# A selective scan with experts behind it: all tokens scanned tile by tile, with the decays in shorter runs, and experts from step 34

**Profile.** One profiled execution on the slowest core, in us unless ns is written; L12 is line 12 of the kernel. 1 busy time (PEld: TensorE's weight loads), 2 busy tenths in 40 slices (PEclk: granted clock), 3 DMA queues, 4 the chain that ended last, 5 costly groups with the idle time before them and its releaser, 6 DMA issues.

```text
span 207.7 us, 3238 instructions; the slowest of 8 cores (203.9 to 207.7 us)
## 1 busy us (share of the span) xinstructions
PE 179.6 (86%) x1023; PEld 123.7 (60%) x1023; DVE 167.2 (80%) x321; ACT 102.2 (49%) x263; POOL 100.1 (48%) x94
## 2 busy tenths in 40 slices
PE   4895598858979999966989989996999699999990
PEld 1453343313354543643658867775887599999990
DVE  5469899999999899669799999999979965352323
ACT  2179596699429975404222233332213256666660
POOL 7308405867747577431545746792554563031001
PEclk9999955555555555585599999999599879999998
DMA  5002039120000068000000000000000000000000
GB/s 85 24 19 27 14 55 319 54 24 0 0 0 11 17 168 231 21 12 0 3 0 0 0 0 3 2 2 3 13 2 0 3 0 0 17 2 0 16 0 13
DMA packets 9465, 6.02 MB, mean 29 GB/s; under 512 B 2264, under 2 KB 8424, under 8 KB 9448
## 3 DMA queue, kind: packets, MB, share of 16 engines
q1 hardware_dynamic: 9448, 5.82, 11.4%
HBM read 4.96 MB, written 0.46 MB: 26 GB/s over the span
## 4 chain that ended last, share of the span: by engine, by line
PE 34%; DVE 21%; issue 12%; ACT 4%; DVEq 0%; POOLq 0%; POOL 0%; ACTq 0%
DVE state L1056 9%; PE h_bank L858 7%; PE drive L778 6%; PE y_bank L871 6%; DVE term L1072 5%; PE misc L820 5%; PE c_rows L797 3%; ACT decay L615 3%; PE drive L871 2%; PE drive L858 1%; DVE attn_shift L1094 1%; PE c_rows L858 1%; DVE ffn_acc L1143 1%; DVE gate_p L1116 1%; PE misc L838 1%
## 5 line engine op out<-in xcount | busy, mean ns | idle before, releaser
L528 POOL TENSOR_TENSOR y_acc<-y_acc,term 128x512 f32<-128x512 f32 x56 | 71.1, 1272 | 37.8 <-DVE term L1072 37.4
L1056 DVE TENSOR_TENSOR_SCAN state<-decay,drive 128x512 f32<-128x512 f32 x64 | 77.6, 1213 | 4.2 <-PE drive L778 3.4
L778 PE MATMUL drive<-b_spread,u_rows 128*128 128x128 bf16 x256 | 55.1, 406 | 9.6 <-DVE state L1056 5.9
L649 ACT ACTIVATE hidden<-h_bank,late 128x128 f32<-128x128 f32 x96 | 30.7, 364 | 50.4 <-PE h_bank L858 50.1
L615 ACT ACTIVATE decay<-delta,a_neg 128x252 f32<-128x252 f32 (+1 forms) x88 | 45.4, 591 | 9.1 <-DVE state L1056 7.4
L778 PEld LDWEIGHTS drive<-b_spread,u_rows 128*128 128x128 bf16 x256 | 33.8, 154 | 23.6 <-DVE state L1056 15.2
L1072 DVE TENSOR_TENSOR term<-state,c_rows 128x512 f32<-128x512 f32 x56 | 37.2, 664 | 0.0
L858 PE MATMUL h_bank<-z2T,w_up 128*128 128x128 f32 x192 | 34.8, 308 | 0.0
L797 PE MATMUL c_rows<-c_sb,chunk_rows 12*128 12x512 bf16 (+1 forms) x64 | 32.5, 507 | 1.2 <-DVE term L1072 1.2
L858 PEld LDWEIGHTS h_bank<-z2T,w_up 128*128 128x128 f32 x192 | 27.8, 208 | 5.5 <-issue 3.1
L871 PE MATMUL y_bank<-w_down,hidden 128*128 128x128 f32 x192 | 27.1, 287 | 1.2 <-DVE ffn_acc L1143 0.8
(11 more groups left out here) (153 smaller groups left out, 173.3 us busy)
## 6 DMA issues: line engine op xcount, KB each, us to landing
w_up<-in_W SPq DMA_DIRECT2D x1, 2048.0 KB
w_down<-in_W SPq DMA_DIRECT2D x8, 256.0 KB
b_spread<-b_rep SPq DMA_DIRECT2D x48, 8.0 KB
x_in<-in_x SPq DMA_DIRECT2D x2, 128.0 KB, 3.2
out<-z_tok SPq DMA_DIRECT2D x4, 64.0 KB, 1.6
c_parts_dram<-cb_part SPq DMA_DIRECT2D x2, 96.0 KB, 2.4
c_sb<-c_parts_dram SPq DMA_DIRECT2D x6, 32.0 KB
late<-in_late SPq DMA_DIRECT2D x1, 160.5 KB, 3.7
```

The lines of the kernel that those rows point to most:

```text
L528: nc.gpsimd.tensor_tensor(sums, sums, term[:, a % TERM_RING, :, :], ALU.add).then_inc(term_added, 1)
L649: nc.scalar.activation(hidden[:, unit % HIDDEN_RING, :], up_bank(unit)[:, 0:P], ACT.Gelu, bias=b_up[:, e, k:k + 1]).then_inc(hidden_ready, 1)
L778: last = nc.tensor.matmul(to[:, n, :, :], u_rows[:, h * HBLOCKS + q, :], b_spread[k][:, :, q, first:first + GROUP], start=True, stop=True)
L1056: nc.vector.tensor_tensor_scan(state[:, i % STATE_RING, :], decay[:, decay_slot(h, g), w, :, :].rearrange("p n t -> p (n t)"), drive[i % 2 ...
```

**Starting point.**

| | before |
|---|---|
| median of 3 runs | 209.43 us (207.69 to 210.67) |
| the profiled execution | 209.48 us |
| its span on the slowest core | 207.7 us (cores 203.9 to 207.7) |
| TensorE matmul busy | 179.6 us, 86% |
| VectorE busy | 167.2 us, 80% |
| ScalarE busy | 102.2 us, 49% |
| GpSimd busy | 100.1 us, 48% |
| granted TensorE clock, 45 to 90 us | 0.50 |
| granted TensorE clock, 105 to 135 us | 1.00 |
| the first and the last scan begin at | 24.3 and 162.7 us |

**Computes.**

```python
x = x + _layernorm(attn(_layernorm(x)))      # all on (8, 512, 128) f32; eps 1e-5
x = x + _layernorm(ffn(_layernorm(x)))

def attn(x):                                 # DIM 128, STATE 64, chunks of 64 tokens, DT_RANK 8
    xn = x * rsqrt(mean(x * x) + 1e-6) * norm_w
    delta_lo, Bs, Cs = split(einsum('bld,pd->blp', xn, x_proj_w), [8, 72])
    delta = softplus(einsum('blr,dr->bld', delta_lo, dt_proj_w) + dt_proj_b)
    A = -exp(A_log)                          # (128, 64)
    # in every chunk of 64 tokens, from h = 0:
    #   h = exp(dt[..., None] * A) * h + dt[..., None] * bt[:, None, :] * xt[..., None]
    #   y = einsum('mdn,mn->md', h, ct)
    return einsum('bld,od->blo', y + xn * D, out_proj_w)

def ffn(x):                                  # 8 experts, hidden 512, top 2
    gate = softmax(x @ w_gate.T)
    cw = one_hot(top_k(gate, 2)) * scores    # summed over the two
    h = gelu(einsum('td,edh->teh', x, W1) + b1)          # exact gelu
    y = einsum('teh,ehd->ted', h, W2) + b2
    return einsum('ted,te->td', y, cw)
```

**Change tried.** The groups that are scanned together are none now (`TOGETHER = (0, 0)`): each tile gets all its 8 groups in 16 steps, and the tiles are done at steps 15, 31, 47 and 63. The decays are made in 28 runs of 8 instructions: four over 128 tokens for tile 0, four over 256 tokens for tiles 0 and 1, four over 128 for tile 1, and eight over 128 for each of tiles 2 and 3. A run for tile 2 or 3 takes the slot of tile 0 or 1 once that scan is over. The first tile's copies (z2T, weights, bias) stand in ScalarE's queue behind 184, 208 and 216 of the 224 decays; its gate is in TensorE's queue at step 22. The tables that place the work on the steps are new; the units of the four tiles start at steps 34, 47, 62 and 80, tile 0 with a run of eight ups behind an `attend`, and beside the scans there are 9 units to four steps. The loads of `w_down` are issued earlier, as scratch data moves out of its place, and `z` is turned for both halves at once. Hunks that only rename, move a bank or add a semaphore are left out.

```diff
@@ -48,7 +48,7 @@
 TCHUNKS = P // CHUNK
 
 
-TOGETHER = (7, 4)
+TOGETHER = (0, 0)
 
 
 def scan_order():
@@ -67,19 +67,17 @@
 ADDS_BEFORE = [sum(g > 0 for _, g, _ in ORDER[:i]) for i in range(STEPS)]
 
 
-DECAY_SLOTS = GROUPS
-TWICE = 3
-
-
-def decay_slot(h, g):
-    if h == 0:
-        return g % TWICE
-    return g if g >= TWICE else (GROUPS + g) % TWICE
-
-
-def last_scan(h, g):
-
-    return max(i for i, step in enumerate(ORDER) if step[:2] == (h, g))
+def decay_runs():
+
+    half = GROUPS // 2
+    runs = [(0, 1, g) for g in range(half)]
+    runs += [(0, 2, g) for g in range(half, GROUPS)]
+    runs += [(1, 1, g) for g in range(half)]
+    return runs + [(j, 1, g) for j in range(HTILES, TILES) for g in range(GROUPS)]
+
+
+RUNS = decay_runs()
+RUN_OF = {(j + n, g): r for r, (j, many, g) in enumerate(RUNS) for n in range(many)}
 
 
 
...
@@ -201,11 +200,8 @@
         xnT = sb("xnT", [P, TOK])
 
         skipT = xnT
-        soft_pos = scratch[:, 0:TOK]
-        soft_abs = scratch[:, TOK:2 * TOK]
-
-        u_slots = scratch[:, 2 * TOK:4 * TOK].bitcast(BF16).rearrange("p (q s t) -> p q s t", s=SLOTS, t=BLOCK)
-        b_slots = scratch[:, 4 * TOK:6 * TOK].bitcast(BF16).rearrange("p (q s t) -> p q s t", s=SLOTS, t=BLOCK)
+        soft_pos = x_mid[:, :, :].rearrange("p j d -> p (j d)")
+        soft_abs = zn_tok[:, :, :].rearrange("p j d -> p (j d)")
         delta = sb("delta", [P, TOK])
         u = soft_abs
         u_rest = soft_pos
@@ -220,10 +216,14 @@
         b_rep = sb("b_rep", [P, HALVES, SPANS, HBLOCKS, SPAN], BF16)
         b_spread = [sb(f"b_spread{i}", [P, BLOCK, HBLOCKS, SPAN], BF16) for i in range(SPANS)]
         c_sb = sb("c_sb", [HALVES * C_ROWS, STATE, CHUNK], BF16)
-        decay = sb("decay", [P, DECAY_SLOTS, HCHUNKS, GROUP, CHUNK])
+        decay = sb("decay", [P, GROUPS, HCHUNKS, GROUP, CHUNK])
         state = sb("state", [P, STATE_RING, GROUP * CHUNK])
         term = sb("term", [P, TERM_RING, GROUP, CHUNK])
         y_acc = [sb(f"y_acc{h}", [P, GROUP, HTOK]) for h in range(HALVES)]
+
+        late_sums = y_acc[1][:, :, :].rearrange("p n t -> p (n t)")
+        u_slots = late_sums[:, 0:2 * TOK].bitcast(BF16).rearrange("p (q s t) -> p q s t", s=SLOTS, t=BLOCK)
+        b_slots = late_sums[:, 2 * TOK:4 * TOK].bitcast(BF16).rearrange("p (q s t) -> p q s t", s=SLOTS, t=BLOCK)
 
 
         warm = state[:, 0, :].bitcast(BF16)[:, 0:GROUP * CHUNK]
...
@@ -425,18 +426,16 @@
             sp.wait_ge(spread_zeroed_dve, 1)
             sp.wait_ge(b_rep_ready, 2)
             spread(0, 1)
-            sp.dma_start(b_down[:, :], b_down_in).then_inc(ffn_loaded, 16)
+            sp.dma_start(b_down[:, :], b_down_in).then_inc(b_down_loaded, 16)
             sp.dma_start(w_up[:, :, :], W1.rearrange("e p h -> p e h")).then_inc(ffn_loaded, 16)
             c_rows_of(1)
+
+            for e in range(EXPERTS):
+                sp.dma_start(w_down[:, e, :, :], W2[e].rearrange("(k p) d -> p k d", p=P)).then_inc(ffn_loaded, 16)
 
             sp.wait_ge(b_rep_ready, 4)
             sp.wait_ge(drive_shown, last_use(0, 0) + 1)
             spread(1, 0)
-
-            sp.wait_ge(u_turned, CHUNKS)
-
-            for e in range(EXPERTS):
-                sp.dma_start(w_down[:, e, :, :], W2[e].rearrange("(k p) d -> p k d", p=P)).then_inc(ffn_loaded, 16)
 
             sp.wait_ge(drive_shown, last_use(0, 1) + 1)
             spread(1, 1)
...
@@ -598,23 +597,21 @@
                 nc.scalar.copy(u_rows[:, first:first + CBLOCKS, :].rearrange("p q d -> p (q d)"),
                                h_bank[w % 2][:, :]).then_inc(u_rows_ready, 1)
 
-            def skip(h):
-                act.wait_ge(z_turned, h + 1)
-                nc.scalar.activation(skipT[:, toks(h)], (y_bank, misc)[h][:, 0:HTOK], ACT.Copy, scale=const["d_skip"]).then_inc(skip_ready, 1)
-
-            def decays(h, g, first=0, last=GROUP):
-
-                both = h == 0 and g >= TWICE
-                if first == 0 and h * GROUPS + g >= TWICE:
-
-                    act.wait_ge(scanned, last_scan(0, h * GROUPS + g - TWICE) + 1)
-                slot = decay_slot(h, g)
-                slots = slice(slot, g + 1, g - slot) if both else slice(slot, slot + 1)
-                steps = delta[:, :] if both else delta[:, toks(h)]
-                for n in range(first, last):
-                    nc.scalar.activation(decay[:, slots, :, n, 1:CHUNK],
-                                         steps.rearrange("p (h w t) -> p h w t", w=HCHUNKS, t=CHUNK)[:, :, :, 1:CHUNK],
-                                         ACT.Exp, scale=a_neg[:, g * GROUP + n:g * GROUP + n + 1]).then_inc(decay_ready, 1)
+            def skip():
+                act.wait_ge(z_turned, 1)
+                act.wait_ge(u_ready, 2)
+                nc.scalar.activation(skipT[:, :], y_bank[:, :], ACT.Copy, scale=const["d_skip"]).then_inc(skip_ready, 1)
+
+            def decays(r, n):
+
+                j, many, g = RUNS[r]
+                chunk = j % HTILES * TCHUNKS
+                if n == 0 and j >= HTILES:
+
+                    act.wait_ge(scanned, STEP_OF[0, g, chunk + TCHUNKS - 1] + 1)
+                nc.scalar.activation(decay[:, g, chunk:chunk + many * TCHUNKS, n, 1:CHUNK],
+                                     delta[:, j * P:(j + many) * P].rearrange("p (w t) -> p w t", t=CHUNK)[:, :, 1:CHUNK],
+                                     ACT.Exp, scale=a_neg[:, g * GROUP + n:g * GROUP + n + 1]).then_inc(decay_ready, 1)
 
             act.wait_ge(w_dt_shown, 1)
             nc.scalar.copy(w_dt[:, :], y_bank[:, 0:DIM]).then_inc(w_dt_ready, 1)
...
@@ -682,31 +679,31 @@
                     if d == U_ROWS_AFTER[1][w]:
                         u_rows_of(1, w)
                 if d == SKIP_AFTER:
-
-                    act.wait_ge(u_ready, 2)
-                    for h in range(HALVES):
-                        skip(h)
-                if d == TWICE * GROUP:
+                    skip()
+                if d == (len(RUNS) - HTILES * GROUPS) * GROUP:
 
                     act.wait_ge(delta_ready, 2)
                 if d == FIRST_Z2_AFTER:
                     turn_z2(0)
-                if d < (GROUPS + TWICE) * GROUP:
-                    h, g = divmod(d // GROUP, GROUPS)
-                    decays(h, g, d % GROUP, d % GROUP + 1)
+                if d == FIRST_WEIGHTS_AFTER:
+                    turn_weights(0)
+                if d == FIRST_BIAS_AFTER:
+                    start_acc(0)
+                if d < len(RUNS) * GROUP:
+                    decays(*divmod(d, GROUP))
             nc.scalar.preload_act_table_set("gelu_and_others")
             act.wait_ge(ffn_loaded, 16 * FFN_LOADS)
             for i in range(LAST):
-                for j in range(TILES):
-                    if i == Z2_AT[j] and j > 0:
+                for j in range(1, TILES):
+                    if i == Z2_AT[j]:
                         turn_z2(j)
                     if i == COMBINE_AT[j]:
                         turn_weights(j)
                     if i == BIAS_AT[j]:
                         start_acc(j)
-                for s in slots_at(i):
-                    if s < TILES * UNITS:
-                        gelu(s)
+                for j, s in slots_at(i):
+                    if s < UNITS:
+                        gelu(j * UNITS + s)
 
         @block.tensor
         def _(pe):
...
@@ -864,8 +863,8 @@
                 pe.wait_ge(hidden_ready, unit + 1)
                 if k == 0:
 
-                    wait_for(pe, expert_added, j * EXPERTS + e - (1 if j > HTILES or j == HTILES and e > 0 else 0))
-                    if j == HTILES and e == 1:
+                    wait_for(pe, expert_added, j * EXPERTS + e - (1 if j > FREE_TILE or j == FREE_TILE and e > 0 else 0))
+                    if j == FREE_TILE and e == 1:
 
                         pe.wait_ge(scanned, STEPS)
                 nc.tensor.matmul(experts_bank(j, e)[:, 0:DIM], hidden[:, unit % HIDDEN_RING, :], w_down[:, e, k, :],
...
@@ -928,13 +926,13 @@
                     if i == BIAS_AT[j]:
                         show_bias(j)
 
-                for s in slots_at(i):
-                    if s < TILES * UNITS:
-                        up(s)
-                for s in slots_at(i):
+                for j, s in slots_at(i):
+                    if s < UNITS:
+                        up(j * UNITS + s)
+                for j, s in slots_at(i):
                     if s in LAST_SLOTS:
                         for k in range(KT):
-                            down(LAST_SLOTS.index(s) * KT + k)
+                            down(j * UNITS + LAST_SLOTS.index(s) * KT + k)
 
         @block.vector
         def _(dve):
@@ -1047,14 +1045,14 @@
                 h, g, w = ORDER[i]
                 if w % TCHUNKS == 0:
 
-                    dve.wait_ge(decay_ready, GROUP * (g + 1 if h == 0 or g >= TWICE else GROUPS + g + 1))
+                    dve.wait_ge(decay_ready, GROUP * (RUN_OF[h * HTILES + w // TCHUNKS, g] + 1))
                 if i == 0:
```

(112 more changed lines are left out.)

**Forecast.** ScalarE's short decays ahead of tile 0's z2T copy were to hold up TensorE's gate and VectorE. The span: 119 us to step 36, 69 beside the experts, 36 behind, sum 224; predicted 224 us, 8 chances in 10 for 211 to 232.

**Outcome.** The edit cost 13.2% of the run time.

| | before | after |
|---|---|---|
| median | 209.51 us (4 runs, 207.69 to 210.67) | 237.37 us (4 runs, 237.28 to 237.54) |
| the profiled execution | 209.48 us | 237.29 us |
| its span on the slowest core | 207.7 us | 235.5 us (cores 226.4 to 235.5) |
| ScalarE busy | 102.2 us | 127.4 us |
| TensorE matmul busy | 179.6 us | 180.7 us |

The kernel became 13% slower: ratio 1.1322, 95% interval 1.1238 to 1.1406. The table splits the 27.8 us by which the span grew: 25.25 us are lost up to scan 36, 7.0 us more up to scan 63 (72.76 instead of 65.72), and 4.5 us come back behind it. TensorE's busy time is the same within 1.1 us, so nearly all of what was added is time in which it stood.

What follows compares the result with a forecast made beforehand.

Steps and rivals of the forecast that it cites:

- The main cause: ScalarE's queue: tile 0's z2T copy behind 184 decays comes at about 90 us; TensorE and VectorE stand for 16 us.
- the forecast's terms: Time of the z2T copy: some 13 decays done at 24.4 us, then 139 x 0.305 + 32 x 0.41 plus 8 us.
- The price of a short decay: On ScalarE, a decay of 126 columns takes about 0.305 us; 192 of them and 32 of 252 take 72 us, not 45.
- The step that failed: Scans beside the experts, after step 36: 66 us before, 69 us with some 12 units more beside them.
- the tail of 43.7 us: Stretch behind the scans: shrinks from 43.7 to 36 us, three or four experts fewer left at 1.79 us each.
- Two smaller terms: Step 36 near 119 us, where it was at 97.0; and 36 us behind the scans, where it was 43.7.
- with less wait between: Behind the scans: less wait between the remaining experts, part of the shrinking from 43.7 to 36 us.
- The other side, 203 us: ScalarE's short decays overlap better, the copy is there by step 22, only the shorter tail counts; faster by over 2%: 0.06.

**Why the prediction was right in its direction and wrong in its size.**

**The main cause: right, and the kernel's loss is mostly this.** The prediction named ScalarE's 192 short decays and the z2T copy behind 184 of them, for which TensorE's gate of tile 0 waits at step 22. The copy was forecast for about 90 us and came at 90.00. So close a hit is in part luck: the forecast's terms come to 88 us and have none for the 5.3 us in which ScalarE waited for other engines on its way there, and decays somewhat cheaper than reckoned gave a part of that back. TensorE stood 18.1 us for it and VectorE 17.25 (forecast 16). ScalarE was busy 25 us longer than before (127.4 against 102.2 us), and these microseconds count only where something behind them in the same queue is waited for: tile 0's copy in the changed kernel, and, once that copy is early, the gelu table as well (the ups were ready at 99.5 us and the first gelu began at 104.6). With the copies alone moved ahead in the queue the wait was gone and the ratio to the kernel before fell from 1.132 to 1.079; with longer decays on top of that and of the later turning of tiles 1 and 2, it fell from 1.047 to 1.019. Those are 5.4 and 2.8 points, good to about one and a half and to about one, together 8.2 of 13.2, or 17 us of 28. With seven of eight decays of tiles 2 and 3 left out, and nothing moved, the kernel took 214.8 us, 1.3% above the kernel before; there the clock beside the experts held as well, so this is not the decays' share alone.

**The price of a short decay: right.** 0.305 us was read off the slope between runs of 252 and of 504 columns; 72 of 126 columns took 21.02 us, 0.292 apiece. So a column costs little beside the start of the instruction: twice the instructions for the same columns is 2 x 0.292 instead of 0.41 us. The Trainium skill, "VectorE: DVE Perf Modes", section "The TRN2 errata — SBUF-src ops pay a fixed extra latency per instruction", gives a ScalarE instruction from SBUF to SBUF 224 cycles plus one per element at 1.2 GHz. An estimate from that is 0.292, 0.397 and 0.607 us for 126, 252 and 504 columns; the traces, with 0.292, 0.41 and 0.62 in a run, agree to about 3%.

**The step that failed: "The scans beside the experts took 66 us more; with some 12 units more beside them, 69."** From scan 36 to the end of scan 63 it was 74.0 us (122.27 to 196.24). Of this miss 1.2 us is a slip of reading: the 66 us run to the start of the last scan and the tail of 43.7 us from its end, so that scan itself is in no term; from start to start it was 72.8 us. The rest is a wait and a clock that the step put at nothing. The new table has TensorE turn z2 of tiles 1 and 2 in the very step in which VectorE writes it (37 and 53), one step after it in the kernel before (46 after 45, 64 after 63). TensorE stood 3.48 and 2.32 us for it, and on the slowest core the granted clock was then at 0.50, its lower level of 1.2 GHz, until about 134 us and until about 182 us; a run of four matmul records of the ups (two ups) took 1.06 us or more there, and with the clock at 1.00 it takes 0.71 or less. With these steps two later, and the same units beside the scans, scans 36 to 63 took 65.4 us between their starts instead of 72.8, and the ratio fell from 1.132 to 1.100; so more units were not the reason, and the 3 us put on for them did not show. Most of it is the clock: in the changed kernel four of the eight cores kept 1.00 behind the second wait and took 67.0 us, and the slowest core lost 5.8 us more. The step makes 5 of the 11.5 us by which the span exceeded the forecast sum (235.5 against 224). The forecast had counted work, and read no wait and no fall of the clock for the places of the new table.

**Two smaller terms.** Scan 36 was put at 119 us and came at 122.3: the eight ups behind tile 1's `attend` were not priced. VectorE stood 6.27 us for the first expert, while TensorE did 16 matmul records of the attend in 3.78 us at the lower clock and then the ups in pairs, each pair waiting for ScalarE's gelu. Behind the scans, 36 us were forecast and 39.3 measured (196.2 to 235.5). There are 17 additions left instead of 21, as reckoned, but VectorE waits 16.3 us for the downs there, 13.7 before; "with less wait between" did not come about. No run takes this part by itself.

**The other side, 203 us: it did not come.** It wanted short decays that overlap better than the slope says, and they kept to the slope.

**The range, 211 to 232, missed 237.37** by 5.4 us. All three misses of the sum were of one sign, and the 1.8 us by which the timed value lies above the span, known from the profile before, had been left off as a hedge. Without the waits and the low clock of the failed step the ratio of 1.100 is 230 us beside the kernel before of the result (an estimate), which is inside the range.

**What to carry to other kernels.**

A copy that another engine waits for is priced by the work that stands ahead of it in its engine's queue: add that up to a time, and compare it with the time at which the waiting engine gets there, even for an engine that is busy half of the span. Cutting ScalarE's instructions to half the columns nearly doubles their number for little less time each (0.292 against 0.41 us); make them as long as the data allow, and put what is waited for ahead of those that are not. When a table of steps is moved, look for a consumer in the step of its producer: two waits of 3.5 and 2.3 us in TensorE's queue cost the scans beside them 1.6 us on the cores whose clock held behind the second, and 7.4 us on the slowest core, where it came down.

**What the runs showed of the hardware.**

The same wait has two prices. In a kernel in which tiles 2 and 3 got their decays in one instruction each, all eight cores waited 2.31 or 2.32 us for z2 of tile 2. On two the same matmul then took 0.48 and 0.47 us, and over 145 to 165 us they had a mean granted clock of 0.66 and have 84 and 86 matmul records; on six it took 0.33 us, the clock stayed at 1.00 and they have 112 to 116. The kernel's time is that of its slowest core, so one such core is enough: the six spans are 209.6 to 211.7 us, the two 217.0 and 216.5. In three of that kernel's four executions the slowest core took 217.0 to 218.4 us, in the fourth 213.8. And a profile of one core can show a stretch (165 to 182 us of the changed kernel, 1.00 on cores 0, 2, 5 and 7, 0.60 on cores 1 and 3) that its neighbour does not have.

The Trainium skill, "TensorE: Matmul & The Clock Gate", section "What's actually happening", says that the array's clock is gated to 1.2 GHz by default and runs at 2.4 GHz when the engine has been busy of late. The traces agree on the two levels and on idle time ahead of a fall. Where the fall comes after 2.32 us on one core and not on another, the trace does not show why, and no run here tells it.
